# Expert groups whose tiles are already full run inside the last graph slots

## The chip, the cores and the metric

The kernel runs on one core of a Trainium2 chip. The metric is the device time of one execution in microseconds (us). PE is TensorE, PEld its weight loads, DVE is VectorE, ACT is ScalarE, POOL is GpSimd, SP is SyncE. A q behind an engine (PEq, SPq) is its queue of instructions and DMA issues.

## The reference, cut to what matters

`x` is 128 graphs of 128 nodes with 128 channels, 16,384 tokens; `adj` has one 128 x 128 mask for each graph.

```python
x = x + gnn(layernorm(x), adj)          # per graph: attention over its own nodes
#   logits = Ax + Ay + h a12 h^T; leaky_relu; where(adj > 0); softmax; elu(feat W1 + att feat W2)
x = x + ffn(layernorm(x))               # per token:
#   H = gelu(xf @ W1 + b1)                          128 -> 512
#   probs = softmax(H @ Wg + bg)                    8 experts
#   e = argmax(probs);  out = probs[e] * (H @ Wd[e] + bd[e])
```

Each token goes to one of eight experts, which only the first half of the ffn tells.

## The kernel before

**Stage 1** takes the graphs four at a time: 32 graph groups of 512 tokens, in software-pipelined slots. In slot t each engine works at several groups at once: PE makes `t_fT` and `t_g` of group t-1, `t_f2` and `t_lg` (logits) of t-2, `t_pT` and `t_hout` (attention output) of t-3, `t_xT` and `t_hid` (first ffn layer, for the routing alone) of t-5, `t_gcol`, `t_gate` and `t_rank` (expert and place of each token) of t-6. DVE adds the ranks to a running count `carry` (`d_route`, group t-7), and POOL scatters the group's 512 rows (the token, its probability, its mean and its deviation) into the DRAM scratch `rows` with four indirect DMAs (`send`, L424). Each expert has its own region in `rows`. POOL also takes both powers that a layernorm needs (`power`, L391 and L393): that of group t-4 is what DVE's `d_norm2` of slot t+1 waits for, and PE's `t_xT` waits for `d_norm2`.

**Between the stages** all counts must be final. DVE turns them into two tables of 136 entries (which row of `rows` a tile of 128 tokens starts at, and whose weights it takes), in about 15 dependent small instructions, four of them over 1,088 elements of one partition (L1161 to L1169). SP and ACT fill each expert's last tile with a block of padding rows (`pad`), wait for all scatters (`scratch_full`), and load the first rows.

**Stage 2** runs 34 expert groups of four tiles: SP loads the rows (`load_rows`), DVE normalizes (`c_norm`), PE transposes (`c_xT`, L658), ACT and DVE split the result into a high and a low part (`c_hi`, `c_lo`), PE makes the hidden layer again (`c_hid`, 12 matmuls of 512 columns, L569 to L571), ACT the gelu (L838), PE the expert's product (`c_y`, L690), DVE bias and scale (`c_bias`, `c_out`), and POOL scatters the result to `out` (`send_out`, L451).

Every engine runs its instructions in the order in which they are written; there are no loops left in the program (all slots are peeled), and the only thing that moves work against other work is a semaphore wait. So each engine's order in a slot, `slot` in stage 1 and `slot_c` in stage 2, is a list written by hand. Line numbers in rows are those of the kernel before.

Of the kernel before, what the change touches and what calls it, by code (L numbers as in the profile page):

```python
# [14 lines left out]
P = 128  # L15
# [9 lines left out]
class Group:  # L25


    def __init__(self, n, ring):
        self.n, self.ring = n, ring % RING
        self.two = self.ring % 2  # L30


def slots(eng, emit, n_groups, depth, peeled):

    looped = (n_groups - peeled) // RING * RING
    for t in range(peeled):
        emit(Group(t, t))
    if looped:
        with eng.Fori(peeled // RING, (peeled + looped) // RING) as k:
            for j in range(RING):  # L40
                emit(Group(k * RING + j, j))
    for t in range(peeled + looped, n_groups + depth):
        emit(Group(t, t))


def back(t, by, n_groups):

    n = t.n - by
    if isinstance(n, int) and not 0 <= n < n_groups:
        return None  # L50
    return Group(n, t.ring - by)


def after(eng, sem, g, ago=0, per=1, last=None):


    n = (g.n - ago + 1) * per
    if isinstance(n, int):
        if n <= 0:
            return  # L60
        if last is not None:
            n = min(n, last * per)
    eng.wait_ge(sem, n)  # L63


def build(nc, x, adj, g_w, g_a1, g_a2, g_a12, g_w1, g_w2, f_w1, f_b1, f_wg, f_bg, f_wd, f_bd, rows, out):
# [11 lines left out]
    DEPTH1, PEEL1 = 7, NG  # L78
    DEPTH2, PEEL2 = 4, NQ

    ctx = ExitStack()
    with ctx:  # L82
# [35 lines left out]
        tile_i = sb("tile_i", [P, NT], I32)  # L118
        tile_no = sb("tile_no", [P, NT])
# [5 lines left out]
        spare = sb("spare", [1, 256])  # L125
        turn = sb("turn", [1, RING])
        used_spare = [0]
# [78 lines left out]
        ps_rank = ps[:, B_SM, 128:128 + (TPG + 1) * NE].rearrange("p (t e) -> p t e", e=NE)  # L206

# [20 lines left out]
        tab = sem("tab")  # L228
        pads_ready = sem("pads_ready")
# [58 lines left out]
        def _(sp):  # L288
# [975 lines left out]
```

## Time and profile before

| | us |
|---|---|
| median of 3 runs (lowest, highest) | 682.2 (681.0, 683.38) |
| the profiled execution | 683.18 |
| its span, first to last instruction | 681.4 |
| PE busy, of the span | 603.5 (89%) |
| DVE, ACT, POOL busy | 512.5, 461.0, 404.7 |

The trace covers the span; the execution's own time is 1.8 us more. PE's first layer of slot 6 (`t_gcol`) starts at 53.4 us and that of slot 34 at 378.0, so a full stage-1 slot takes 11.59 us. PE's last instruction of stage 1 starts at 414.0, its first of stage 2 at 431.4, and a group of stage 2 takes 6.82 us. A matmul's end is modelled, so on PE the distance from one start to the next is what to read, not the duration.

### The profile page before, as it was taken

Reading aid. Unit: us, or ns where it says so; the run is one execution under the profiler, and the core shown is the slowest. Engines: PE = TensorE matmul, PEld = TensorE weight load, DVE = VectorE, ACT = ScalarE, POOL = GpSimd, SP = SyncE. Lnnn points to the kernel's source line nnn. Section 1 sums busy time; section 2 is a strip of 40 time slices with the busy share of each in tenths; the row PEclk is TensorE's granted clock in tenths of the full one; section 3 lists DMA queues with packets and bytes.
Section 4 is the critical chain, followed back from the end, with each engine's and each line's share of the span. In section 5 each row is a group of like instructions: output and inputs, shape, how many; then the busy total and the mean of one; then the engine's idle time right before and its main releaser. Section 6 shows DMA issues by size and latency. Waiting matters only on the chain. (4 is left out here: it accounts for less than half of the span.)

```text
span 681.4 us, 16076 instructions
## 1 busy us (share of the span) xinstructions
PE 603.5 (89%) x4170; PEld 497.9 (73%) x4170; DVE 512.5 (75%) x2132; ACT 461.0 (68%) x972; POOL 404.7 (59%) x553
## 2 busy tenths in 40 slices
PE   3879999999999999999999761499999999999993
PEld 2657777777777777777777540399999999899993
DVE  4688999999999999999999736356565655555651
ACT  1559999999999999999999851354545454535350
POOL 5132776767676767677676555035656565555566
PEclk9989999999999999999999976699999999999997
DMA  5531312121212213131210012213232333232320
GB/s 144 149 84 33 91 52 87 57 83 60 81 62 60 83 48 91 53 91 53 87 56 25 26 33 64 64 42 84 75 83 78 81 79 79 71 80 73 81 57 29
DMA packets 66346, 47.84 MB, mean 70 GB/s; under 512 B 9144, under 2 KB 60856, under 8 KB 66259
## 3 DMA queue, kind: packets, MB, share of 16 engines
q1 hardware_dynamic: 56626, 29.15, 16.1%
q0 software_dynamic: 8480, 17.13, 7.9%
q8 instruction: 38, 0.62, 0.4%
q10 hardware_dynamic: 1152, 0.54, 0.3%
q14 instruction: 50, 0.40, 0.2%
HBM read 29.13 MB, written 18.17 MB: 69 GB/s over the span
## 5 line engine op out<-in xcount | busy, mean ns | idle before, releaser
L424 POOL DMA_INDIRECT rows<-rowb,desti x128 | 140.3, 1096 | 105.3 <-DVE desti L1096 74.0
L838 ACT ACTIVATE hT<-ps,b1f 128x512 f32<-128x512 f32 x136 | 92.2, 690 | 121.0 <-PE ps L571 120.3
L451 POOL DMA_INDIRECT out<-xb,desti x136 | 132.6, 975 | 49.7 <-issue 49.1
L690 PE MATMUL ps<-wd,hT 128*128 x1088 | 126.9, 275 | 0.0
L690 PEld LDWEIGHTS ps<-wd,hT 128*128 128x128 f32 x1088 | 124.2, 192 | 0.1
L569 PE MATMUL ps<-xT_hi,w_hi 128*128 128x512 f32 x264 | 115.0, 436 | 7.2 <-ACT xT_hi L778 3.0
L571 PE MATMUL ps<-xT_lo,w_hi 128*128 128x512 f32 x264 | 105.8, 401 | 0.0
L570 PE MATMUL ps<-xT_hi,w_lo 128*128 128x512 f32 x264 | 105.7, 400 | 0.0
L787 ACT ACTIVATE hT<-ps,b1f 128x512 f32<-128x512 f32 x128 | 81.1, 693 | 1.4 <-PE ps L571 0.9
L1193 DVE TENSOR_TENSOR xT_lo<-ps,xT_hi 128x512 fp32r<-128x512 f32 x34 | 23.5, 691 | 66.0 <-PE ps L658 58.4
L569 PEld LDWEIGHTS ps<-xT_hi,w_hi 128*128 128x128 f32 x264 | 50.8, 192 | 23.5 <-issue 6.0
L1226 DVE SCALAR_TENSOR_TENSOR xb<-ps,rowb 128x128 f32<-128x128 f32 x136 | 38.3, 344 | 35.8 <-PE ps L690 35.8
L571 PEld LDWEIGHTS ps<-xT_lo,w_hi 128*128 128x128 f32 x264 | 50.7, 192 | 12.2
L570 PEld LDWEIGHTS ps<-xT_hi,w_lo 128*128 128x128 f32 x264 | 51.2, 194 | 7.9 <-issue 0.2
L749 ACT ACTIVATE relu<-ps,vcol 128x128 f32<-128x128 f32 x128 | 36.6, 369 | 23.1 <-PE ps L522 22.4
L549 PE MATMUL ps<-f,pT 128*128 128x128 f32 x256 | 49.5, 275 | 0.0
L761 ACT ACTIVATE pr<-lg,nmax 128x128 f32<-128x128 f32 x128 | 49.4, 390 | 0.1
L548 PE MATMUL ps<-w1g,fT 128*128 128x128 f32 x256 | 49.4, 275 | 0.0
L522 PE MATMUL ps<-fT,gT 128*128 128x128 f32 x256 | 47.1, 306 | 0.0
L787 ACT ACT_TABLE_LOAD x32 | 41.1, 1283 | 7.5 <-PE ps L571 4.2
L1182 DVE TENSOR_SCALAR xn<-rowb 128x128 f32<-128x128 f32 x136 | 38.8, 350 | 9.3 <-DMA rowb<-rows 9.2
L448 POOL TENSOR_TENSOR turn<-half 1x1 f32<-1x1 f32 x34 | 7.0, 206 | 65.1 <-DVE xb L1226 65.1
(147 smaller groups left out, 1345.1 us busy)
## 6 DMA issues: line engine op xcount, KB each, us to landing
rowb<-rows SPq DMA_DIRECT2D x132, 66.0 KB
xb<-x SPq DMA_DIRECT2D x32, 256.0 KB, 2.9
adjb<-adj SPq DMA_DIRECT2D x32, 256.0 KB, 3.3
out<-xb,desti POOLq DMA_INDIRECT x136, 2.3
rows<-rowb,desti POOLq DMA_INDIRECT x128, 2.3
bd<-L_ffn_bd SPq DMA_DIRECT2D x1, 512.0 KB, 5.6
rows<-padrow ACTq DMA_DIRECT2D x4, 66.0 KB, 1.8
rows<-padrow SPq DMA_DIRECT2D x4, 66.0 KB, 2.0
```

What stands on the lines that cost most here:

```text
L424: nc.gpsimd.indirect_dma_start(rows[:, :], bass.IndirectOffsetOnAxis(desti[:, g.ring, b:b + 1], 0), rowb[:, g.ring, b, :], None, bounds_ch ...
L451: nc.gpsimd.indirect_dma_start(out_rows[:, :], bass.IndirectOffsetOnAxis(ctok[:, q.ring, b:b + 1], 0), cout[:, q.ring, b, :], None, bounds ...
L522: m = nc.tensor.matmul(bank(B_L)[:, b, :], gT[:, g.two, b * P:(b + 1) * P], fT[:, g.ring, b * P:(b + 1) * P], start=False, stop=True)
L548: nc.tensor.matmul(bank(B_H)[:, b, :], fT[:, g.ring, b * P:(b + 1) * P], w1g[:], start=True, stop=False)
L549: m = nc.tensor.matmul(bank(B_H)[:, b, :], pT[:, g.two, b * P:(b + 1) * P], f2[:, g.ring, b, :], start=False, stop=True)
L569: nc.tensor.matmul(acc, w_hi, hi, start=True, stop=False)
L570: nc.tensor.matmul(acc, w_lo, hi, start=False, stop=False)
L571: return nc.tensor.matmul(acc, w_hi, lo, start=False, stop=True)
L690: m = nc.tensor.matmul(bank(B_Y + q.two)[:, b, :], chT[:, q.two, h, b * P:(b + 1) * P], wd[:, bass.ds(w * (NCH * C) + h * C, C)], start=(h ...
L761: nc.scalar.activation(pr[:, g.two, b, :], lg[:, g.two, b, :], ACT.Exp, bias=nmax[:, g.two, b:b + 1], accum_out=psumr[:, g.two, b:b + 1]). ...
L787: nc.scalar.activation(hT[:, g.two, h, :], ps[:, HID_BANK[h], :], ACT.Gelu, bias=b1f[:, h:h + 1]).then_inc(S["hid_ok"], 1)
L838: nc.scalar.activation(chT[:, q.two, h, :], ps[:, B_CHID + h, :], ACT.Gelu, bias=b1f[:, h:h + 1]).then_inc(C_["hid"], 1)
```

## The change

Stage 1 and stage 2 overlap. After 18 of the 32 graph groups (`GA`), whatever the routing, at least 64 tiles (`TA`) are full: 18 x 512 tokens less at most 127 left over for each expert. DVE now makes a first table for these 64 tiles inside slots 24 and 25 (`first_tiles`), and 16 expert groups (`QA`) can run from them. From slot 26 (`T0`) to slot 38 every slot is a `slot_both`: the graph work of slot t and, beside it, `c_norm` and `c_xT` of expert group t-26, `c_hid` of t-27, `c_y`, `c_out` and `send_out` of t-28. Slots 33 to 38 are those in which the graph pipeline drains. From slot 39 (`END1`) on only expert work is left, as before.

A table is now built with one tile per partition, so that its steps are a few elements long, and PE turns the column into a row (`tables`). The second table, for the other 72 tiles, is made by DVE at the end of slot 38 (`last_tiles`), after which SP writes the padding rows, four of them after its loads of slot 38 and four after those of slot 39; ACT no longer takes half of the padding and of the first loads. The expert work has its own SBUF tiles (`crow`, `cxn`, `chT`, ...) in place of those it shared with stage 1. PSUM has no free bank, so in shared slots the expert products go into the banks of stage 1 (`hid_bank`, `y_bank`), with waits on both sides: `t_lg` waits for `c_out` of the same slot, `c_xT` for `d_gate` 0, `t_xT` and `t_gate` for `c_lo` of the slot before.

The core of the diff:

```diff
-    DEPTH1, PEEL1 = 7, NG
-    DEPTH2, PEEL2 = 4, NQ
+    DEPTH1 = 7
+
+
+    GA = NG // 2 + 2
+    TA = (GA * N - NE * (P - 1)) // P // TPG * TPG
+    TB = NT - TA
+    QA = TA // TPG
+    T0 = GA + 8
+    END1 = NG + DEPTH1
+    SLOTS = T0 + NQ + 3
...
+        crow = sb("crow", [P, RING, TPG, ROW])
+        cxn, chT = sb("cxn", [P, 2, TPG, C]), sb("chT", [P, 2, NCH, N])
+        cx_hi, cx_lo = sb("cx_hi", [P, 2, N], F32R), sb("cx_lo", [P, 2, N], F32R)
+        cout = sb("cout", [P, RING, TPG, C])
+        ctok = sb("ctok", [P, RING, TPG], I32)
...
+        ps_tabs = (ps[0:1, B_SM, 0:TA], ps[0:1, B_SM, TA:2 * TA]), (ps[0:1, B_G, 0:TB], ps[0:1, B_G, TB:2 * TB])
...
+        def hid_bank(q, h):
+
+            return (B_HID + 1, B_G, B_L, B_HID)[h] if q + 1 + T0 < END1 else B_CHID + h
...
+        def y_bank(q):
+
+            return B_L if q + 2 + T0 < END1 else B_Y + q % 2
...
+        def first_full(eng):
+
+            for s in sent:
+                eng.wait_ge(s, 16 * TPG * GA // 2)
+            eng.wait_ge(row_tab_ok, 1)
...
-            pad(sp, range(0, NE, 2))
-            scratch_full(sp)
...
+                q = back(c_slot(t), -1, NQ)
...
+                if q.n == 0:
+                    first_full(sp)
+                if q.n == QA:
+                    scratch_full(sp)
                 after(sp, C_["out"], q, RING)
...
+            for n in range(SLOTS):
+                t = Group(n)
+                load_rows(t)
+                load(t)
+                if n == END1 - 1:
+                    pad(sp, range(0, NE // 2))
+                if n == END1:
+                    pad(sp, range(NE // 2, NE))
...
@@ POOL @@
             def slot(t):
                 send(t, range(TPG))
+                send_out(t)
...
@@ PE @@
+                after(pe, C_["out"], c_slot(t), 2)
...
+            def tables(k):
+
+                n = (TA, TB)[k]
+                pe.wait_ge(tcol_ok, k + 1)
+                nc.tensor.transpose(ps_tabs[k][0], tcol[0:n, 0:1], ident[0:n, 0:n])
+                nc.tensor.transpose(ps_tabs[k][1], tcol[0:n, 1:2], ident[0:n, 0:n]).then_inc(tabT_ps, 1)
...
+            def c_xT(t):
+                after(pe, C_["xn"], q)
+                after(pe, C_["x_lo"], q, 1)
+                if shared(t):
+                    after(pe, S["gsum_ok"], t, 6, last=NG)
...
+            def c_hid(t):
+                after(pe, C_["x_hi"], q)
+                after(pe, C_["x_lo"], q)
+                for h in range(NCH):
+                    if shared(t) and h == 0:
+                        pe.wait_ge(S["hid_ok"], min((t.n - 5) * NCH + 2, NG * NCH))
...
+                    if hid_before(q.n, h):
+                        pe.wait_ge(C_["hid"], hid_before(q.n, h))
+                    hidden(h, ps[:, hid_bank(q.n, h), :], cx_hi[:, q.two], cx_lo[:, q.two]).then_inc(C_["hid_ps"], 1)
...
+            def slot_both(t):
+                t_gcol(t)
+                t_xT(t)
+                c_y(t, c_experts(t))
+                t_f2(t)
+                t_fT(t)
+                t_pT(t)
+                t_hid(t, (0,))
+                t_hid(t, (1,))
+                t_lg(t)
+                t_g(t)
+                t_gate(t)
+                t_hid(t, (2, 3))
+                t_hout(t)
+                c_xT(t)
+                c_hid(t)
+                t_rank(t)
 
             def slot_c(t):
-                for h in range(NCH):
-                    c_hid(t, h)
+                c_hid(t)
                 experts = c_experts(t)
                 c_xT(t)
-                for b in range(TPG):
-                    c_y(t, experts, b)
-
-            slots(pe, slot_c, NQ, DEPTH2, PEEL2)
+                c_y(t, experts)
+                if t.n == END1:
+                    tables(1)
...
+            for n in range(T0):
+                slot(Group(n))
+            for n in range(T0, END1):
+                slot_both(Group(n))
+            stage_1_done()
+            for n in range(END1, SLOTS):
+                slot_c(Group(n))
...
@@ DVE @@
+            def step(ins):
+                done[0] += 1
+                ins.then_inc(tab, 1)
+                dve.wait_ge(tab, done[0])
...
+            def into_rows(k):
+
+                lo, hi = ((0, TA), (TA, NT))[k]
+                dve.wait_ge(tabT_ps, k + 1)
+                V.tensor_scalar(row_tab[:, lo:hi], ps_tabs[k][0], float(NE * REGION), None, ALU.min).then_inc(row_tab_ok, 1)
+                V.tensor_scalar(wd_tab[:, lo:hi], ps_tabs[k][1], float(NE - 1), None, ALU.min).then_inc(wd_tab_ok, 1)
...
+            def first_tiles(t, k):
+
+
+                if t.n != GA + 6 + k // 6:
+                    return
+                if k == 0:
+                    dve.wait_ge(S["carried"], GA)
+                    step(V.tensor_tensor(cnt[:], carry[:], region0[:], ALU.subtract))
+                    step(V.tensor_copy(cnti[:], cnt[:]))
+                if k == 1:
+                    step(V.tensor_scalar(cntj[:], cnti[:], 7, None, ALU.arith_shift_right))
...
+                if k == 3:
+                    V.tensor_scalar(gain[:], full[:], -float(P), float(REGION), ALU.mult, ALU.add)
+                    ends(full)
+                if k == 4:
+                    passed(gain)
+                if k == 5:
+                    V.scalar_tensor_tensor(tcol[:, 0:1], part_f[:], float(P), tst[:], ALU.mult, ALU.add).then_inc(tcol_ok, 1)
+                    step(V.tensor_tensor(left[:], full[:], incl[:], ALU.subtract))
+                if k == 6:
+                    into_rows(0)
...
+            def last_tiles(t):
+
+
+                if t.n == END1 - 1:
+                    dve.wait_ge(S["carried"], NG)
+                    V.tensor_copy(next_row[:], carry[:]).then_inc(pads_ready, 1)
+                    step(V.tensor_tensor(cnt[:], carry[:], region0[:], ALU.subtract))
...
+                    passed(gain2)
+                    V.tensor_tensor(tcol[:, 0:1], trow[:], tst[:], ALU.add).then_inc(tcol_ok, 1)
+                if t.n == END1:
+                    into_rows(1)
...
+            def slot_both(t):
                 d_norm2(t)
                 d_route(t, 0)
                 d_prob(t, 0)
...
                 d_route(t, 3)
                 d_probs(t)
                 d_x2(t)
-                d_v(t)
                 d_probs_n(t)
                 d_xlo(t)
+                c_out(t)
+                d_v(t)
                 d_f2(t)
                 d_stats2(t)
+                d_aggr2(t)
+                d_stats(t)
+                d_aggr(t)
+                c_norm(t)
+                d_mask(t)
+                d_gate(t, 0)
                 d_leaky(t)
-                d_aggr2(t)
-                if not filling:
-                    d_stats(t)
-                d_gate(t, 0)
-                if not filling:
-                    d_aggr(t)
                 d_gate(t, 1)
                 d_max(t)
                 d_gate(t, 2)
-                d_mask(t)
                 d_gate(t, 3)
+                c_bias(t, c_experts(t))
...```

Three places in the order, without times. The first is PE's head of a full slot: `t_gcol` and `t_xT`, then what follows them. Before:

```order
L600 MATMUL ps<-hT,wg 32x512 x4
L562 MATMUL ps<-ident,xn 128x128 x4
L506 MATMUL ps<-w2v,fT 128x129 x4
L521 MATMUL ps<-maskb,far 128x128
L522 MATMUL ps<-fT,gT 128x128
```

Now, in slot 28 to 32 (`wd_tab` is the table of weights, `wd,chT` the expert product, 16 such matmuls):

```order
L627 MATMUL ps<-hT,wg 32x512 x4
L583 MATMUL ps<-ident,xn 128x128 x4
L721 TENSOR_LOAD wd_tab
L737 ISA
L737 MATMUL ps<-wd,chT 128x128
...
L525 MATMUL ps<-w2v,fT 128x129 x4
L503 MATMUL ps<-ident,fn 128x128 x4
L553 MATMUL ps<-ident,pr 128x128 x4
L590 MATMUL ps<-xT_hi,w_hi 128x512
```

The expert product of group t-28 stands between `t_xT` and `t_f2`, and the logits (L521, L522) have moved behind the first two hidden chunks. The second place is POOL, from one scatter of rows to the next. Before:

```order
L424 DMA rows<-rowb,desti 132224x132 x4
L391 TENSOR_SCALAR ve<-rowb 128x4
L393 TENSOR_TENSOR rowb<-ve,half 128x4
L391 TENSOR_SCALAR ve<-mv 128x4
L393 TENSOR_TENSOR rstd<-ve,half 128x4
L401 TENSOR_SCALAR xb<-xb 128x512
```

Now:

```order
L443 DMA rows<-rowb,desti 132224x132 x4
L456 TENSOR_TENSOR turn<-half 1x1
L459 DMA out<-cout,ctok 16384x128 x4
L410 TENSOR_SCALAR ve<-rowb 128x4
L412 TENSOR_TENSOR rowb<-ve,half 128x4
L410 TENSOR_SCALAR ve<-mv 128x4
```

The power that `d_norm2` of the next slot waits for stands behind four more indirect DMAs. The third place is SP at the end of slot 38, where the padding was one block ahead of all row loads (`next_row` is where an expert's rows end, L353 and L354 a row load). Before:

```order
L322 DMA adjb<-adj 128x4x128
L276 TENSOR_LOAD next_row
L276 ISA x2
L277 ISA
L277 DMA rows<-padrow 128x132
```

Now:

```order
L354 DMA crow<-rows 128x132
L289 TENSOR_LOAD next_row
L289 ISA x2
L290 ISA
L290 DMA rows<-padrow 128x132
...
L353 TENSOR_LOAD row_tab
L353 ISA x2
L354 ISA
L354 DMA crow<-rows 128x132
```

Four blocks of padding stand between the loads of expert group 13 and those of group 14, and four more ahead of those of group 15.

## Rows read from the trace of the kernel before

**Rows 1.** Busy time by stretch: us, busy of each engine, PE clock, DMA.

```profile
240.00:340.00 100.00, 95.72 (x680) 74.51 (x673) 97.91 (x439) 93.65 (x220) 68.32 (x95) 1.00 0.24 72
400.00:440.00 40.00, 15.42 (x62) 10.86 (x62) 17.03 (x65) 11.91 (x18) 14.49 (x16) 0.62 0.22 60
520.00:600.00 80.00, 79.14 (x561) 71.85 (x561) 47.39 (x162) 35.67 (x56) 47.70 (x58) 1.00 0.30 79
```

**Rows 2.** Timeline of PE, a stage-1 slot: start, us, line, op, idle before.

```profile
251.16 1.07 PE L600 MATMUL ps<-hT,wg 128*32 128x512 f32 x8
252.66 1.06 PE L506 MATMUL ps<-w2v,fT 128*128 128x129 f32 x8
...
254.88 0.60 PE L483 MATMUL ps<-ident,fn 128*128 128x128 f32 x4
255.96 0.66 PE L533 MATMUL ps<-ident,pr 128*128 128x128 f32 x4 [0.48 <-DVE pr L964]
...
258.07 1.02 PE L493 MATMUL ps<-fT,pair 128*128 128x512 f32 x2
...
260.76 0.38 PE L548 MATMUL ps<-w1g,fT 128*128 128x128 f32 x2
...
285.91 1.06 PE L600 MATMUL ps<-hT,wg 128*32 128x512 f32 x8
```

**Rows 3.** Timeline of PE, a group of stage 2.

```profile
550.20 0.48 PE L569 MATMUL ps<-xT_hi,w_hi 128*128 128x512 f32 x1
...
553.09 0.61 PE L658 MATMUL ps<-ident,xn 128*128 128x128 f32 x4
553.53 3.74 PE L690 MATMUL ps<-wd,hT 128*128 x32
557.02 0.47 PE L569 MATMUL ps<-xT_hi,w_hi 128*128 128x512 f32 x1
```

**Rows 4.** Timeline of ACT, the gelus of a stage-2 group.

```profile
551.24 2.73 ACT L838 ACTIVATE hT<-ps,b1f 128x512 f32<-128x512 f32 x4 [3.60 <-PE ps L571]
```

**Rows 5.** Timeline of ACT, the head of a stage-1 slot.

```profile
250.35 1.28 ACT L796 ACT_TABLE_LOAD   x1
```

**Rows 6.** Timeline of DVE, a stage-1 slot.

```profile
251.91 0.18 DVE L1072 TENSOR_REDUCE gs<-ge 128x4 f32<-128x32 f32 x1
...
255.82 0.68 DVE L1025 TENSOR_TENSOR xT_lo<-ps,xT_hi 128x512 fp32r<-128x512 f32 x1
```

**Rows 7.** Timeline of POOL: scatter and power of stage 1, a scatter of stage 2.

```profile
255.32 1.54 POOL L424 DMA_INDIRECT rows<-rowb,desti  x1 [2.25 <-DVE desti L1096]
257.17 0.97 POOL L424 DMA_INDIRECT rows<-rowb,desti  x1 [0.30 <-issue]
...
261.06 1.10 POOL L393 TENSOR_TENSOR rowb<-ve,half 128x4 f32<-128x4 f32 x1
...
454.16 0.97 POOL L451 DMA_INDIRECT out<-xb,desti  x1 [0.30 <-issue]
```

**Rows 8.** Timeline of PE between the stages.

```profile
431.35 1.09 PE L658 MATMUL ps<-ident,xn 128*128 128x128 f32 x4 [17.13 <-DVE xn L1182]
```

**Rows 9.** Timeline of DVE between the stages.

```profile
415.15 0.16 DVE L1153 TENSOR_TENSOR cnt<-carry,region 128x8 f32<-128x8 f32 x1
...
416.71 0.17 DVE L1160 TENSOR_SCALAR gain<-ntile 128x8 f32<-128x8 f32 x1
...
430.09 1.11 DVE L1182 TENSOR_SCALAR xn<-rowb 128x128 f32<-128x128 f32 x4 [7.26 <-DMA rowb<-rows]
```

**Rows 10.** Timeline of the DMA issues between the stages.

```profile
426.71 3.56 ACTq L820 DMA_DIRECT2D rowb<-rows  x4
```

**Rows 11.** Timeline of SP between the stages.

```profile
416.27 3.83 SPq L277 DMA_DIRECT2D rows<-padrow  x4
```

**Rows 12.** Timeline of PE and POOL at the end.

```profile
663.38 7.31 PE L690 MATMUL ps<-wd,hT 128*128 x64
678.07 0.97 POOL L451 DMA_INDIRECT out<-xb,desti  x1 [0.30 <-issue]
```

More of the change, by code:

```diff
@@ L25, with __init__ @@
 class Group:
[L28 to L43, printed above, removed]
+    def __init__(self, n):
+        self.n, self.ring, self.two = n, n % RING, n % 2
 def back(t, by, n_groups):
     n = t.n - by
-    if isinstance(n, int) and not 0 <= n < n_groups:
-        return None
-    return Group(n, t.ring - by)
+    return Group(n) if 0 <= n < n_groups else None
 def after(eng, sem, g, ago=0, per=1, last=None):
[L57 to L63, printed above, removed]
+    n = g.n - ago + 1
+    if last is not None:
+        n = min(n, last)
+    if n > 0:
+        eng.wait_ge(sem, n * per)
 def build(nc, x, adj, g_w, g_a1, g_a2, g_a12, g_w1, g_w2, f_w1, f_b1, f_wg, f_bg, f_wd, f_bd, rows, out):
@@ L176, in build @@
         ntile = sb("ntile", [P, NE])
+        full = sb("full", [P, NE])
+        left = sb("left", [P, NE])
+        room = sb("room", [P, NE])
+        taken = sb("taken", [P, NE + 1])
+        skip = sb("skip", [P, 1])
         upn = sb("upn", [P, NE, NE])
@@ L320, in load @@
                     sp.dma_start(xb[:, 3], x_g[3]).then_inc(x_in[3], 16)
                 after(sp, S["mask_ok"], g, 2)
[L322 to L324 removed]
+                sp.dma_start(adjb[:, g.two], adj_g[g.n]).then_inc(adj_in[g.two], 16)
+                if g.n > 0:
                     load_weights(g.n)
[L327 removed]
@@ new lines, in c_y @@
+            def c_y(t, experts):
+                q = back(c_slot(t), 2, NQ)
+                if q is None:
+                    return
+                after(pe, C_["hid"], q, 0, NCH)
+                if y_before(q.n):
+                    pe.wait_ge(C_["out"], y_before(q.n))
+                if shared(t):
+                    after(pe, S["leaky_ok"], t, 3, last=NG)
+                for b in range(TPG):
+                    for h in range(NCH):
+                        m = nc.tensor.matmul(bank(y_bank(q.n))[:, b, :], chT[:, q.two, h, b * P:(b + 1) * P],
+                                             wd[:, bass.ds(experts[b] * (NCH * C) + h * C, C)], start=(h == 0),
+                                             stop=(h == NCH - 1))
+                    m.then_inc(C_["y_ps"], 1)
@@ L843, in slot_c @@
                 c_hi(t)
-            slots(act, slot_c, NQ, DEPTH2, PEEL2)
+            for n in range(T0):
+                slot(Group(n))
+            for n in range(T0, END1):
+                slot_both(Group(n))
+            for n in range(END1, SLOTS):
+                slot_c(Group(n))
         @block.vector
@@ new lines, in c_norm @@
+            def c_norm(t):
+                q = back(c_slot(t), 0, NQ)
+                if q is None:
+                    return
+                dve.wait_ge(rows_in[q.ring], 16 * TPG * (q.n // RING + 1))
+                after(dve, C_["xT_ps"], q, 2)
+                for b in range(TPG):
+                    m = V.tensor_scalar(cxn[:, q.two, b, :], crow[:, q.ring, b, 0:C], crow[:, q.ring, b, MEAN:MEAN + 1],
+                                        crow[:, q.ring, b, RSTD:RSTD + 1], ALU.subtract, ALU.mult)
+                m.then_inc(C_["xn"], 1)
```

465 lines of the change are left out of this document (250 added, 215 removed).

## Prediction

> **What bounds the kernel now.** I read the busy times by stretch first, then PE's timeline through one slot of each stage, then what stands between the stages, and last the engines that the shared slots will load.
>
> By stretch [rows 1], stage 1 has no slack anywhere: DVE is busy 97.9 of 100 us, PE 95.7, ACT 93.7. A slot takes 11.58 us (three slots from 251.16 to 285.91 [rows 2]). PE's one idle piece in it is 0.48 us before `t_pT`, put down to DVE, so PE itself needs 11.58 - 0.48 = 11.1 us. In stage 2 PE is busy 79.1 of 80 us and the others half: a group takes PE 557.02 - 550.20 = 6.82 us, which is 2.89 for the hidden layer, 0.44 for the transposes and 3.49 for the expert product [rows 3]. Between them, from 400 to 440 us, PE works 15.4 of 40 us, at a granted clock of 0.62, that is partly at 1.2 GHz [rows 1]; the longest piece is 17.13 us in which PE waits for the first rows [rows 8]. So there is little to win by mixing full slots, and the drain, the tables and the refill to win around them.
>
> **Shared slots 28 to 32, five of them.** PE has 11.1 + 6.82 = 17.9 us of work. The others by the same shares [rows 1]: DVE 0.979 x 11.58 + 0.592 x 6.82 = 15.4, ACT 10.8 + 3.0 = 13.9, POOL 7.9 + 4.1 = 12.0. All lie below PE, so PE sets the slot if no wait gets in between. Apart, the two cost 18.4, so only 0.5 us is won per slot. Two loops could hold PE up.
>
> The first runs PE, ACT, DVE, PE. With 0 as the start of `t_gcol`, the last gelu of `c_hid` ends at 0.7 (in stage 2 the four end at 553.97, 0.88 after the hidden layer's last pass gives way to the transposes at 553.09, and `t_rank` takes 0.2 of that [rows 3, 4]). Then ACT loads its table, 1.28 [rows 5], and makes the gate's exponential: DVE can go on at about 2.3. From there to the end of `xT_lo` DVE took 256.50 - 251.91 = 4.6 [rows 6], less 0.15 for `d_v`, which moves behind: 6.75. PE wants `xT_lo` for `t_hid` at 1.0 + 0.5 + 3.5 + 0.9 + 0.5 + 0.5 = 6.9. It just holds. `c_out`, 1.1 us more, ends at 7.9; the logits want it at 8.4.
>
> The second runs over POOL. From the first scatter to the end of the power is 262.16 - 255.32 = 6.84 [rows 7]; the new scatter of `out` between them is four of 0.97 + 0.30 and about 0.4 to start: 5.5. So `d_norm2` is free 12.35 us after `desti`, which by the first loop stands at 4.5: at 16.9, 1.0 ahead of the next slot. `t_xT` wants `d_norm2`, 1.05 long, at 18.9. This also holds, by 0.9.
>
> The registers that PE and DVE load from the table ahead of an expert product I cost at nothing, since PE still has `t_gcol`'s 1.0 us to run; without that cover it would be some tenths a slot. I take 17.9 for the slot: 5 x 17.9 = 89.5. From below it is 15.4, where DVE would bind; from above 20.2, worked out below.
>
> **Slots 26 and 27** have only the first steps of the expert work. DVE binds at 11.6 + 1.05 + 0.6 = 13.2, then PE at 11.1 + 0.44 + 2.89 = 14.4: 27.6.
>
> **Tables, first part.** 18 small dependent steps go into DVE's slots 24 and 25. Such steps follow each other in 0.22 us (1.56 us for seven [rows 9]): 4.0, where DVE has no slack. One of them waits for PE's two transposes, and SP puts the first four row loads, 4.4 us at 1.1 each [rows 10], ahead of the load of `x` for slot 25. I take 5; from below 0, from above 8.
>
> **The drain, slots 33 to 38.** PE's work falls as the graph parts leave: `t_fT` and `t_g` from slot 33 (0.5 + 0.9), `t_f2` and `t_lg` from 34 (2.2), `t_pT` and `t_hout` from 35 (0.6 + 1.8) [rows 2]. That leaves 16.5, 14.3, 11.9, 11.9, and 8.4 and 6.8 for slots 37 and 38. But POOL's loop doesn't shrink: 12.35 plus `d_norm2` to `desti`, 2.5 without `d_norm`, is 14.9. So `t_xT` of slots 35 and 36 waits, 1.9 and 2.8. In slots 37 and 38 `c_xT` waits for `c_norm`, which on DVE stands behind `c_out`, which waits for `c_y`: 2.1 and 3.1. The sum is 16.5 + 14.3 + 13.8 + 14.7 + 10.5 + 9.9 = 79.7; without those waits 69.8, with a us more in each 86.
>
> **Tables, second part, and the padding.** DVE's 16 steps, 3.5 us, stand beside PE's `c_hid`, and the rows of expert group 16 aren't wanted until slot 42, so the tables cost nothing: three groups of 6.82 cover them. If that cover is gone, the old wait of up to 17.13 [rows 8] is the price. What I do charge is SP. Its padding waits for `pads_ready`, at 1.4 before slot 39, then takes four issues of 1.17 [rows 11], then the loads of group 14, 4.4, and 2.2 to land (the rows of the first group were there at 430.09; the last of their issues was the second of a row that began at 426.71 with 1.07 from one to the next [rows 9, 10]). `c_norm` of group 14 comes at 9.9 in place of 8.6, and group 15, behind four more blocks, at 19.1 in place of 16.7. I take 4 us in all; 0 to 8.
>
> **Stage 2 alone, from slot 39.** 23 expert products, 22 hidden layers and 21 transposes are left: 23 x 3.49 + 22 x 2.89 + 21 x 0.44 = 153.1. Then, as before, from PE's last end (670.7) to the end of the span (681.4) 10.7 us, in which POOL scatters the last groups [rows 12].
>
> **The sum.** Slot 26 starts at 285.9 [rows 2] + 5 = 290.9. Plus 27.6, 89.5 and 79.7: slot 39 at 487.7. Plus 4, 153.1 and 10.7: a span of 655.5 against 681.4. The profiled execution is 1.8 longer than its span, 657.3; the median of the runs shown is 1.0 below the profiled one: **656 us**.
>
> **A rule on the port.** In the trace the first scatter of a slot takes 1.54 us, and the others 0.97, while DVE is busy 98% of the time [rows 1, 7]; in stage 2 each takes 0.97. The Trainium skill, SBUF — State Buffer, "Who interferes with whom", says that DVE and GpSimd share one port pair as an exclusive lock, and that the POOL queue's DMAs stand still while DVE holds it. By that rule all eight scatters of a shared slot might pay; by the rows one does. The first is the slower rival below.
>
> **A rule on PE's slack.** Weight loads are busy 74.5% in stage 1 and 89.8% in stage 2 [rows 1]. The Trainium skill, Perfetto Trace Analysis, "Identifying the Most-Contended Engine", calls matmul busy time a bad measure and weight loads a good one. By the rows of starts PE needs 11.1; by that reading 11.58 x 0.745 / 0.898 = 9.6, and the sum would be the lower rival's.
>
> **Rivals.** (a) The weave slips: the first loop has 0.15 us of room at `t_hid` and 0.5 at `t_lg`. If each hand-over costs some tenths more than I read, five slots of 19.5 and a us more in each drain slot give 656 + 8 + 6 = 670. For it: four engines are within 14% of PE's time. Against it: in stage 1, with less room, PE loses 0.48 a slot.
>
> (b) POOL becomes the bound, and the change is slower. Place: the way from `desti` to `d_norm2`. If each scatter takes 1.54 + 0.30, eight take 14.7; with start and power 16.5, plus 3.7 from `d_norm2` to `desti`: a slot of 20.2, and 19.2 in the drain. That is 5 x 2.3 for slots 28 to 32; 2.7 + 4.9 + 5.4 + 4.5 for slots 33 to 36; and about 4 where POOL's lag reaches the output: 656 + 11.5 + 17.5 + 4 = 689. It decides from about 1.5 us per scatter and gap. Against it: three of four scatters in the full stage-1 slot took 0.97.
>
> (c) PE has more slack than its starts show. With 9.6 for its graph work the slot is 16.4: 656 - 7.5 - 3 = 645. Against it: I find no gap between its starts.
>
> (d) The overlap doesn't happen: the first table or the first 64 tiles come late, the expert work of slots 26 to 28 waits in PE's order and holds the graph work with it. Three slots of 6 us at most: 674. Against it: the scatters of group 17 are issued in slot 24, and slot 26 is the first to read.
>
> **How the numbers follow.** Forecast 0.58, its own range 648 to 664; (a) 0.20; (b) 0.08; (c) 0.07; (d) 0.03; the rest, 0.04, between (a) and no change. 644 to 674 leaves out (b) and little else. A difference under 0.3%, about 2 us, can't be told from none. Faster: 0.58 + 0.20 + 0.07 + 0.03 and half of the rest, less some of (a)'s tail: 0.88; the same 0.03; slower 0.09.
>
> **What would show it.** Right: `t_gcol` starts 17 to 19 us apart in slots 28 to 32; no idle piece over 5 us on PE after 285; a granted clock of 1.0 throughout; `t_xT` waiting on POOL's power only from slot 35 on; two short waits of `c_xT` for rows behind the padding. Wrong: slots of 20 us with POOL busy in all of them (b), slots of 19 to 20 with many short idle pieces on PE (a), or a wait of PE after slot 39 for the second table.

## The result, and the profile after

The changed kernel takes 670.1 us (median of 4 runs, 669.7 to 671.2) against 682.2 (4 runs): a ratio of 0.983, with a 95% interval of 0.981 to 0.984. It is faster, by 12 us (1.7%) and not by the 26 of the forecast. The profiled execution has a span of 667.9 us at a mean granted clock of 0.981.

By the terms of the forecast's sum, with the start of `t_gcol` (L627) as the start of a slot:

| term (us) | forecast | measured |
|---|---|---|
| start of slot 26 | 290.9 | 289.4 |
| slots 26 and 27 | 27.6 | 30.3 |
| slots 28 to 32 | 89.5 | 88.4 |
| slots 33 to 38 | 79.7 | 85.1 |
| slot 39 to PE's last end, with the padding | 157.1 | 157.4 |
| PE's last end to the end of the span | 10.7 | 17.2 |
| span | 655.5 | 667.9 |

Three terms were too small: by 2.7, 5.4 and 6.5 us. Busy time of the changed kernel by stretch (us, then PE, PEld, DVE, ACT, POOL with counts, PE clock, DMA): slot 27; slots 28 to 32; 36; 37; 39 to 41; the rest up to PE's end. It answers to [rows 1].

```profile
302.37:319.75 17.38, 14.65 (x99) 11.09 (x95) 15.97 (x65) 14.28 (x31) 8.20 (x12) 1.00 0.23 63
319.75:408.19 88.44, 88.21 (x640) 73.26 (x636) 73.50 (x315) 71.19 (x151) 58.84 (x76) 1.00 0.26 71
...
454.27:470.53 16.26, 13.71 (x85) 11.08 (x82) 8.24 (x34) 9.48 (x15) 10.73 (x15) 0.90 0.19 54
470.53:483.89 13.36, 10.38 (x69) 8.16 (x66) 6.46 (x30) 7.07 (x11) 7.75 (x10) 0.87 0.24 57
...
493.28:516.86 23.58, 21.23 (x147) 18.48 (x146) 12.83 (x50) 11.34 (x19) 11.17 (x13) 1.00 0.34 93
516.86:650.70 133.84, 133.30 (x943) 121.11 (x941) 76.46 (x266) 60.17 (x94) 79.82 (x98) 1.00 0.26 72
```

In the five full shared slots PE is busy 88.21 of 88.44 us and the others have slack: the weave holds. PE's timeline through one of them (start, us, line, op), to set beside [rows 2, 3]:

```profile
355.29 1.07 PE L627 MATMUL ps<-hT,wg 128*32 128x512 f32 x8
356.29 0.66 PE L583 MATMUL ps<-ident,xn 128*128 128x128 f32 x4
356.78 3.74 PE L737 MATMUL ps<-wd,chT 128*128 x32
360.36 1.06 PE L525 MATMUL ps<-w2v,fT 128*128 128x129 f32 x8
...
369.35 0.60 PE L686 MATMUL ps<-ident,cxn 128*128 128x128 f32 x4
...
372.80 1.06 PE L627 MATMUL ps<-hT,wg 128*32 128x512 f32 x8
```

372.80 - 355.29 is 17.51, and no row has an idle piece before it: both loops of the forecast held. The weight loads are busy 73.26 of 88.44 us here, 83%, with no slack left on PE. The Trainium skill's Perfetto Trace Analysis, "Identifying the Most-Contended Engine", would read slack from that share; here the starts were right, and rival (c) fell.

GpSimd in the same slot, which answers to [rows 7]:

```profile
360.57 1.41 POOL L443 DMA_INDIRECT rows<-rowb,desti  x1 [3.52 <-DVE desti L1192]
...
364.83 0.98 POOL L443 DMA_INDIRECT rows<-rowb,desti  x1 [0.30 <-issue]
...
366.16 1.17 POOL L459 DMA_INDIRECT out<-cout,ctok  x1 [0.16 <-issue]
...
370.20 0.97 POOL L459 DMA_INDIRECT out<-cout,ctok  x1 [0.30 <-issue]
...
371.55 1.05 POOL L412 TENSOR_TENSOR rowb<-ve,half 128x4 f32<-128x4 f32 x1
```

Only the first scatter of each four is long here, 1.41 and 1.17 us; rival (b) wanted 1.54 for all eight. DVE is busy 83% of these slots (73.50 of 88.44). The lock of the Trainium skill's SBUF — State Buffer, "Who interferes with whom", which that section ties to DVE's 2-port modes and to DVE's second SBUF input against GpSimd's reads, doesn't show as a stretch of every scatter.

**Where slots 33 to 38 lost time.** In slot 36 GpSimd's power stands behind four scatters of finished rows, DVE's `xn` waits for it, and PE for `xn`:

```profile
455.34 1.05 POOL L412 TENSOR_TENSOR rowb<-ve,half 128x4 f32<-128x4 f32 x1
...
456.43 1.12 DVE L1110 TENSOR_SCALAR xn<-rowb 128x128 f32<-128x128 f32 x4 [2.52 <-POOL rowb L412]
...
457.60 1.00 PE L583 MATMUL ps<-ident,xn 128*128 128x128 f32 x4 [2.27 <-DVE xn L1110]
```

That wait was forecast, with 2.8 us. What follows it was not. Stretches of slots 36 and 37:

```profile
454.27:458.00 3.73, 1.46 (x14) 0.56 (x12) 1.54 (x9) 2.18 (x3) 2.40 (x5) 0.97 0.13 40
458.00:462.00 4.00, 4.00 (x24) 4.00 (x23) 1.35 (x5) 1.07 (x2) 2.21 (x3) 0.60 0.05 17
462.00:466.00 4.00, 3.99 (x27) 3.20 (x25) 2.47 (x10) 1.75 (x2) 2.58 (x4) 1.00 0.15 51
...
478.00:482.00 4.00, 4.00 (x13) 3.26 (x14) 2.71 (x11) 2.54 (x4) 3.26 (x4) 0.57 0.55 114
```

Behind each of the two waits PE works at a granted clock of 0.60 and 0.57, for the most part at 1.2 GHz. So these two waits are paid twice. In slots 37 and 38:

```profile
475.40 1.13 DVE L1326 SCALAR_TENSOR_TENSOR cout<-ps,crow 128x128 f32<-128x128 f32 x4 [1.76 <-PE ps L737]
...
476.44 1.11 DVE L1277 TENSOR_SCALAR cxn<-crow 128x128 f32<-128x128 f32 x4
...
477.90 0.78 PE L686 MATMUL ps<-ident,cxn 128*128 128x128 f32 x4 [2.10 <-DVE gsum L1135]
...
483.89 3.83 PE L737 MATMUL ps<-wd,chT 128*128 x32 [0.89 <-ACT chT L902]
...
488.81 1.11 DVE L1277 TENSOR_SCALAR cxn<-crow 128x128 f32<-128x128 f32 x4
...
489.97 0.66 PE L686 MATMUL ps<-ident,cxn 128*128 128x128 f32 x4 [2.24 <-DVE cxn L1277]
```

`cxn` and the gate's sum stand behind `c_out` on DVE. The forecast (2.1 and 3.1) had `cxn` alone; in slot 37 it is the gate's sum, `gsum`, that ends PE's wait. The 0.89 for `c_y` is new. Behind the 2.24 of slot 38 the clock stayed at 1.00.

**The close.** GpSimd's last scatter, and what SyncE waits for at the end of the changed kernel (us in total, times, longest):

```profile
658.08 0.97 POOL L459 DMA_INDIRECT out<-cout,ctok  x1 [0.30 <-issue]
```

```profile
SPq L72 <- PEq L72: 7.4, 1, 7.4
```

and the same wait in the kernel before:

```profile
SPq L82 <- PEq L82: 1.0, 1, 1.0
```

From PE's end to the end of the last scatter it is 8.4 us in both kernels. From there to the end of the span it is 8.8 us in the changed one and 2.4 before [rows 12]. In that time only GpSimd's closing drain is open, an instruction of its sequencer that the timeline leaves out and that the view of a line shows (duration in ns as least, median and most, then the first and last start in us), changed and before:

```profile
L72 POOLq DRAIN  x1: 13582/13582/13582, 654.0 to 654.0; - x1
```

```profile
L82 POOLq DRAIN  x1: 7170/7170/7170, 674.0 to 674.0; - x1
```

It ends 8.58 us behind the last scatter, before 2.16. The rows of SyncE put the wait down to PE's queue, which had ended by 650.7. The last of the DMAs' packets starts at 659.8 (before: 679.8), and SyncE's own wait for all landings ends at 660.2 (680.2 before), so the rows are out, and it is not their landing.

### The profile page after: what moved, and what is told of

It reads as the page before. It is cut to its first block and busy times, and to the rows that moved or that the text cites. A ratio compares the mean times of both kernels' runs of the same rounds, so it can differ in the third digit from the quotient of the medians.

```text
span 667.9 us, 16009 instructions
## 1 busy us (share of the span) xinstructions
PE 604.0 (90%) x4174; PEld 497.0 (74%) x4174; DVE 509.0 (76%) x2154; ACT 463.9 (69%) x974; POOL 401.1 (60%) x551
## 3 DMA queue, kind: packets, MB, share of 16 engines
q0 software_dynamic: 8480, 17.13, 7.7%
## 5 line engine op out<-in xcount | busy, mean ns | idle before, releaser
L443 POOL DMA_INDIRECT rows<-rowb,desti x128 | 139.3, 1089 | 122.9 <-DVE desti L1192 93.7
L459 POOL DMA_INDIRECT out<-cout,ctok x136 | 134.4, 988 | 45.3 <-issue 45.3
L902 ACT ACTIVATE chT<-ps,b1f 128x512 f32<-128x512 f32 x136 | 91.2, 689 | 78.8 <-PE ps L592 77.8
L737 PE MATMUL ps<-wd,chT 128*128 x1088 | 129.0, 278 | 0.9 <-ACT chT L902 0.9
L737 PEld LDWEIGHTS ps<-wd,chT 128*128 128x128 f32 x1088 | 125.6, 194 | 2.9 <-issue 2.7
L875 ACT ACTIVATE hT<-ps,b1f 128x512 f32<-128x512 f32 x128 | 81.4, 691 | 0.4
L1326 DVE SCALAR_TENSOR_TENSOR cout<-ps,crow 128x128 f32<-128x128 f32 x136 | 38.3, 345 | 34.8 <-PE ps L737 34.8
L590 PE MATMUL ps<-cx_hi,w_hi 128*128 128x512 f32 x136 | 57.3, 421 | 0.3 <-ACT chT L902 0.3
L590 PE MATMUL ps<-xT_hi,w_hi 128*128 128x512 f32 x128 | 56.7, 443 | 1.1 <-ACT hT L875 0.8
L591 PE MATMUL ps<-cx_hi,w_lo 128*128 128x512 f32 x136 | 54.4, 400 | 0.0
L1288 DVE TENSOR_TENSOR cx_lo<-ps,cx_hi 128x512 fp32r<-128x512 f32 x34 | 23.5, 691 | 39.3 <-PE ps L686 36.4
L591 PE MATMUL ps<-xT_hi,w_lo 128*128 128x512 f32 x128 | 50.7, 396 | 0.0
L592 PE MATMUL ps<-xT_lo,w_hi 128*128 128x512 f32 x128 | 50.6, 396 | 0.0
L569 PE MATMUL ps<-f,pT 128*128 128x128 f32 x256 | 50.0, 278 | 0.0
L1110 DVE TENSOR_SCALAR xn<-rowb 128x128 f32<-128x128 f32 x128 | 36.7, 350 | 13.1 <-POOL rowb L412 12.1
```

The source lines that it names most:

```text
L443: nc.gpsimd.indirect_dma_start(rows[:, :], bass.IndirectOffsetOnAxis(desti[:, g.ring, b:b + 1], 0), rowb[:, g.ring, b, :], None, bounds_ch ...
L459: nc.gpsimd.indirect_dma_start(out_rows[:, :], bass.IndirectOffsetOnAxis(ctok[:, q.ring, b:b + 1], 0), cout[:, q.ring, b, :], None, bounds ...
L569: m = nc.tensor.matmul(bank(B_H)[:, b, :], pT[:, g.two, b * P:(b + 1) * P], f2[:, g.ring, b, :], start=False, stop=True)
L590: nc.tensor.matmul(acc, w_hi, hi, start=True, stop=False)
L591: nc.tensor.matmul(acc, w_lo, hi, start=False, stop=False)
L592: return nc.tensor.matmul(acc, w_hi, lo, start=False, stop=True)
```

## Experiments

In all kernels that build on the changed one, "PE's path" is from the start of slot 28 to PE's last end, 330.9 us in the changed kernel. The start of slot 24, which no edit touches, lies between 259.5 and 264.1 us in the runs, so whole times of one run differ by that much for no reason of the edit.

**VectorE's order in slots 37 and 38.**

```
+            def slot_late(t):
+                c_norm(t)
...
+                d_gate(t, 0)
+                c_out(t)
```

> Only VectorE's order in slots 37 and 38 is changed: the expert group's normalization (c_norm) first, and the gate's sum ahead of the rows that leave (c_out). In the changed kernel TensorE waits 2.10 us in slot 37 (for gsum) and 2.24 us in slot 38 (for cxn), both behind c_out on VectorE. Theory A (VectorE's order makes these waits): both fall under 0.5 us, slot 39 starts 3.3 to 4.3 us earlier against slot 36's start, and the time falls by about as much, to about 666.5. Rival B (the chain of gelus and table loads on ScalarE sets the pace of these slots): TensorE waits as long, now for the gelus (c_y) or for x_hi, and the time stays within 1 us of 670. The close of the program (last scatter's end on GpSimd to the end of the span: 8.8 us changed, 2.4 before) is not touched: 8.8 by a cause that lies in the program, anything between 2 and 9 if it goes by where the end falls in time.

Measured 667.6 us (ratio to before 0.979, 0.976 to 0.982); PE's path 329.1, 1.8 less. Slot 37, and the first part of the expert product behind it:

```profile
470.45:481.47 11.02, 8.99 (x70) 6.96 (x66) 6.31 (x30) 7.08 (x11) 6.02 (x8) 1.00 0.19 53
```

```profile
481.40:484.90 3.50, 3.43 (x19) 3.44 (x20) 0.92 (x8) 1.46 (x2) 2.79 (x5) 0.63 0.24 73
```

A for slot 37: 11.02 us for 13.36, of which PE's busy time alone fell from 10.38 to 8.99, at a clock of 1.00 for 0.87. In slot 38 the wait of 2.24 went, but `c_y` now waits 1.4 for the gelus and then runs at 0.63: B. Another 1.2 was lost behind the start of slot 39, at the padding.

**GpSimd's power ahead of the scatters of finished rows.**

```
                 send(t, range(TPG))
-                send_out(t)
                 power(t, 4, "stats2", "var_eps2", ve2, ...
+                send_out(t)
```

> Only GpSimd's order is changed: the power for the second normalization goes ahead of the four scatters of finished rows in every slot. In the changed kernel VectorE's xn waits for that power in 8 slots (11.1 us) and TensorE's xT behind it 0.54, 1.29 and 2.27 us in slots 34, 35 and 36. Theory A (the scatters ahead of the power are the cause): these waits fall under 0.3 us each, slot 37 starts 3 to 4 us earlier, time about 666.5. Rival B (power waits for the statistics on VectorE anyway, or the scatters, now later, hold up the next slot's row scatters and through them nothing that TensorE sees): under 1 us of gain. Rival C: the scatters wait behind the power and cout's ring or the rows' scatters come late; 1 to 3 us slower. The close of the program stays 8.8 us if it lies in the program.

Measured 664.1 us (0.976, 0.973 to 0.978); PE's path 324.3, 6.7 less. Slots 35 and 36:

```profile
440.38:452.80 12.42, 12.13 (x86) 9.41 (x82) 9.66 (x42) 9.88 (x16) 8.09 (x11) 1.00 0.21 55
452.80:465.12 12.32, 12.04 (x85) 9.47 (x82) 7.72 (x33) 9.37 (x15) 9.31 (x12) 1.00 0.25 72
```

A, and more than the waits: slot 36 is 16.26 - 12.32 = 3.9 us shorter, 2.27 of wait and 13.71 - 12.04 = 1.7 of clock.

**Half of the padding on ScalarE's queue.**

```
-                if n == END1:
-                    pad(sp, range(NE // 2, NE))
...
+                if n == END1:
+                    pad(act, range(NE // 2, NE))
```

> Only the second half of the padding's DMAs goes from SyncE's queue to ScalarE's, as in the kernel before. In the changed kernel TensorE's c_xT waits 0.17 us in slot 40 and 1.84 us in slot 41 for rows whose loads stand behind the padding on SyncE. Theory A (the queue behind the padding is late): the wait of slot 41 goes, slots 39 to 42 take 2 us less, time about 668. Rival B: ScalarE's four issues (about 3.6 us in the kernel before) hold up its gelus and cost TensorE as much: within 0.5 us. For the close of the program: the kernel before had DMAs on ScalarE's queue and the changed one none; if that decides, the close is 2.4 us here and the time falls by 6 more, to about 662; if not, it stays 8.8 us.

Measured 666.6 us (0.978, 0.975 to 0.980); PE's path 329.5, 1.4 less. PE's waits of slots 39 to 42, 2.3 us in the changed kernel, came down to this one:

```profile
PE ps L684 <- DVE cxn L1277: 0.3, 1, 0.3
```

A: from the start of slot 39 to PE's last end it is 3.4 us less (154.05 for 157.41). The path as a whole gained less, since slot 38, which this edit doesn't touch, took 1.5 more; changed kernel and this one:

```profile
483.89:493.28 9.39, 7.14 (x48) 6.41 (x49) 5.79 (x28) 3.84 (x5) 6.35 (x9) 1.00 0.13 44
```

```profile
485.56:496.44 10.88, 8.63 (x48) 7.50 (x49) 7.04 (x35) 5.11 (x7) 7.17 (x11) 0.85 0.14 45
```

PE's wait for `cxn` is 2.24 us in the one and 2.25 in the other, and the same 48 matmuls run behind it at a granted clock of 1.00 in the one and partly at 1.2 GHz in the other. ScalarE's queue has nothing to do with the close, which is 8.8 again.

**`cx_lo` behind the next slot's normalization, slots 26 to 28.**

```
                 d_norm2(t)
+                if T0 < t.n < T0 + 3:
+                    c_lo(Group(t.n - 1))
```

> Only VectorE's order in slots 26 to 28 is changed: the expert group's cx_lo of slots 26 and 27 goes behind the next slot's first normalization (xn). In the changed kernel slot 27 takes 17.4 us against 14.4 forecast: TensorE waits 1.39 us for xn, 0.68 for fn and 0.66 for pr, and xn stands on VectorE behind cx_lo, which waits for ScalarE's cx_hi and TensorE's c_xT of the slot before. Theory A (cx_lo at the end of slot 26 holds up slot 27): slot 27 takes 15 us, time about 668. Rival B (VectorE is full in slots 26 and 27, 27.9 us busy of 30.3, and its work only moves): slot 27 stays over 16.5 us, time within 0.7 us. The close of the program stays 8.8 us if it lies in the program.

Measured 669.7 us (0.984, 0.982 to 0.986). Slot 27 took 17.39: A as I put it fell. PE's waits in it:

```profile
PE ps L553 <- DVE pr L1060: 0.9, 1, 0.9
PE ps L503 <- issue: 0.7, 1, 0.7
PE ps L583 <- DVE cx_lo L1288: 0.5, 1, 0.5
PE ps L525 <- DVE carry L1185: 0.4, 1, 0.4
```

`xn` is no longer waited for, `cx_lo` itself is, since `t_xT` writes the bank that `cx_lo` reads. So the loop is the suspect, not one instruction in it.

**`c_xT` ahead of `t_hout`, slots 26 and 27.**

```
+                if t.n < T0 + 2:
+                    c_xT(t)
                 t_hout(t)
```

> Only TensorE's order in slots 26 and 27 is changed: the expert group's transposes (c_xT) go ahead of t_hout (1.8 us of matmuls). In the changed kernel slot 27 takes 17.38 us with 2.7 us of waits at its start (xT, fn, pr). Theory A (c_xT at the end of slot 26 makes cx_hi, cx_lo, then xn and the gate's table load late, a loop through three engines that no expert product covers there): slot 27 takes 15 to 16 us. Rival B (VectorE is full in slots 26 and 27, 27.9 of 30.3 us): slot 27 stays above 16.8 us.

One run, 665.6 us. Slot 27:

```profile
301.89:317.71 15.82, 14.59 (x100) 11.05 (x96) 15.10 (x64) 12.55 (x30) 8.21 (x12) 1.00 0.27 69
```

A: 1.56 us less; a VectorE that was full at 17.38 would not have allowed it. At 15.10 of 15.82 us it nearly is full now. PE's path was also 2.0 less, of which I claim nothing: 1.4 of it is slot 36, where PE's wait for `xn` is 2.25 us again but the granted clock behind it stayed at 1.00 in this run:

```profile
451.95:466.77 14.82, 12.28 (x85) 9.47 (x81) 8.01 (x34) 9.47 (x15) 10.32 (x14) 1.00 0.21 60
```

**No overlap.** T0 = 39, with the second table's steps called from VectorE's plain slots.

> The changed kernel with the overlap taken out again: T0 = 39, so the expert groups begin behind the last graph slot; the tables in two parts, the tiles of their own and the early loads stay. Theory A (the overlap of slots 26 to 38 brings most): the old seam's wait of 17 us shrinks to the pipeline's fill, the first table still costs 5, time 672 to 678, so 3 to 8 above the changed kernel with its close of 8.8 us. Rival B (the tables and the early rows bring all, the overlap nothing): 668 to 671. The close of the program (last scatter's end on GpSimd to the end of the span): 2.4 us if the interleaving of the two kinds of scatters makes it 8.8, 8.8 if it lies in the program's other parts.

Measured 679.3 us (0.996, 0.994 to 0.998), a little over A's range: the new seam has waits of 5.6 and 3.4 us for `cxn`.

```profile
PE ps L686 <- DVE cxn L1277: 9.0, 2, 5.6
```

```profile
SPq L72 <- PEq L72: 1.0, 1, 1.0
```

So the tables and the early rows alone bring under 3 us (1.7 against the kernel before in the same runs) and the overlap 9, and the overlap brings the long close with it.

**What the close is not.** The kernel before with two semaphores more:

```
+        more = [sem(f"more{i}") for i in range(2)]
```

> The kernel before with two more semaphores, which nothing uses (the changed kernel has two more, so that its last scatters signal other numbers). Theory S (the close of 8.8 us in the changed kernel goes with the number of semaphores): close 8.8 us, time 688. Rival (it goes with something else): close 2.4 us, time 682.

One run, 681.9 us, close 2.4. And GpSimd's two instructions put back, with three of the orders above:

```
+            nc.gpsimd.iota(tile_i[:], pattern=[[1, NT]], ...
+            nc.gpsimd.tensor_copy(tile_no[:], tile_i[:])
```

> Three changes of order together (the late VectorE order, GpSimd's power first, half of the padding on ScalarE's queue), and two preparing instructions on GpSimd put back that the kernel before had and the changed one lacks (an iota and a cast of 136 numbers, read by nobody), so that GpSimd's program is as long as before. Theory A (the three gains add): slots 37 to 39 and the padding each lose their waits, TensorE's end 6.6 + 2.4 + 2 us earlier than in the changed kernel against slot 28's start; time 659.5 with a close of 8.8 us. Rival B (they overlap, the chain through ScalarE's tables and gelus remains): 662 to 664. For the close: 2.4 us, and so 653, if it goes by the length of GpSimd's program; 8.8 if not.

Measured 659.4 us (0.968, 0.965 to 0.971), PE's path 319.1, 11.8 less; close 8.8 us. The three gains add: 1.8 + 6.7 + 1.4, and 1.9 more. In slot 38 `c_y` again waits 1.4 us but now runs at a granted clock of 1.00 (0.63 in the run with VectorE's order alone), and the slot takes 6.9 us for 8.5. Neither count is the cause of the close.

**Later overlap, and the scatters swapped.** T0 = 33; and

```
+                send_out(t)
                 send(t, range(TPG))
-                send_out(t)
```

> The changed kernel with the overlap begun later, T0 = 33 in place of 26, so that finished rows leave from slot 35 on: the two kinds of scatters alternate in 4 slots in place of 11. Theory L (each alternation adds to the close of the program): close 2.4 + 6.4 x 4 / 11 = 4.7 us. Theory S (any alternation, or the state of the queue that it leaves, adds a fixed piece): 8.8 us. Theory N (other parts of the overlap make it): 2.4 us. The time lies between the changed kernel's 670 and the 679 without overlap.

> The changed kernel with GpSimd's two kinds of scatters the other way round in each slot: the finished rows first, then the graph's rows. For the close: if it goes by the order of the last alternation or by the state that the queue is left in, it is another number than 8.8, most likely 2.4; if every overlap gives it, 8.8. For the time: the power for xn comes behind desti's scatters as before, but the out scatters now wait for the expert product of the slot, so the row scatters come 3 to 5 us later in a slot: 2 to 20 us slower than 670 in the shared slots.

One run each: 673.8 us with a close of 1.9, and 695.5 with one of 8.5. So it is not one piece per alternation of the two kinds of scatters. Swapped, the row scatters wait for the expert product, and the slots from 29 on take 18 to 22 us: worse than I had put it.

**All four changes, without and with a drain.**

```
+                if n == 45:
+                    nc.gpsimd.drain()
```

> The four changes of order together without the drain. If the gains add: 659.35 (three of them) less 1.6 (slot 27) = 657.7, close 8.8. Rival: the gain of slot 27 is given back later (ScalarE, VectorE): 659.

> All four changes of order together (VectorE's late order, GpSimd's power first, half of the padding on ScalarE's queue, c_xT early in slots 26 and 27), and a drain instruction on GpSimd in slot 45, where all row scatters are out and GpSimd is busy about 4 of 6.8 us a slot. Theory A (the close holds something that GpSimd owes from the overlap and can pay earlier): the drain takes 6 to 9 us there, the scatters behind it catch up, the close is 2.4 us, the time about 651.5. Rival B (what is owed is paid at the end only): the drain is short and the close stays 8.8, time 657.7.

Without the drain 657.7 us (0.964, 0.962 to 0.966), as added up. With it 654.4 (0.961, 0.958 to 0.963): the drain ended 7.9 us behind its last scatter, and the closing one still took 5.3. Neither A nor B: something is owed, and 64 scatters later some of it is owed again. The trace of the kernel before adds to this. Inside the 29th group of scatters, and again inside the 61st, GpSimd stands still for 1.8 and 2.0 us over the usual 0.30; the first:

```profile
391.29 1.10 POOL L424 DMA_INDIRECT rows<-rowb,desti  x1 [3.29 <-DVE desti L1096]
394.53 0.97 POOL L424 DMA_INDIRECT rows<-rowb,desti  x1 [2.14 <-issue]
```

These stalls stand behind the 113th and the 241st scatter, there, in its copy with two semaphores more and in the kernel without overlap, the three with the close of 2.4. With T0 = 33 and the close of 1.9 they stand behind the 113th and the 253rd. The changed kernel has neither, only a gap of 0.97 in all behind the 217th. The kernels with GpSimd's power first have one behind the 113th, 1.3 over the usual gap.

**Drains at three places, and one in the kernel before.** The drain above behind slots 41, 50 and 57; and, nothing overlapped,

```
+                if q.n == 20:
+                    nc.gpsimd.drain()
```

> The four changes of order together, and three drains on GpSimd, behind the scatters of slots 41, 50 and 57. In the run with one drain in slot 45 that drain ended 7.9 us behind the last scatter and the closing one, 64 scatters later, 5.3; in the kernel before the closing one comes 23 scatters behind a stall inside a group of scatters and takes 2.2. Theory D (a drain takes about 1 us and 0.065 us for each scatter since the queue was last cleared): about 8 in slot 41, 3.4 in slot 50 (36 scatters), 2.9 in slot 57 (28), 2.1 at the end (16 or 20), time 657.7 - 6.4 = 651.3. Rival X (a drain's length has nothing to do with that count): each 5 to 9, GpSimd falls behind, no gain or a loss against 654.4.

> The kernel before, nothing overlapped, with one drain on GpSimd behind expert group 20, that is 100 scatters behind the stall that stands inside the 29th group of scatters. Theory D (0.065 us for each scatter since the queue was last cleared, interleaved or not): that drain ends 7 to 8 us behind its last scatter, the stall at the 241st scatter goes, and the closing drain, 52 scatters later, takes about 4.4 in place of 2.2: time 684. Theory I (only the interleaving of two kinds of scatters makes a drain long): about 2.2 us in both places, time 682.

The kernel before, one run, 682.6 us. GpSimd's rows around its drain, and SyncE's wait at the end:

```profile
588.85 0.97 POOL L451 DMA_INDIRECT out<-xb,desti  x1 [0.30 <-issue]
598.25 0.18 POOL L448 TENSOR_TENSOR turn<-half 1x1 f32<-1x1 f32 x1 [8.44 <-DVE xb L1228]
```

```profile
SPq L82 <- PEq L82: 3.1, 1, 3.1
```

The drain ended 8.25 us behind its last scatter, the stall behind the 241st was gone, and the closing drain took 4.3: D, without any overlap. With the three drains the four orders take 653.1 us (0.957, 0.954 to 0.959), with drains of 6.6, 3.0, 2.8 and 1.8 us and this at the end:

```profile
SPq L72 <- PEq L72: 0.6, 1, 0.6
```

The close fell by 6.8 us and the time by 4.6, for the 6.4 expected; part of the difference is that slot 28 of the profiled run starts 1.1 us later than in the one without drains.

Drain time by scatters since the last of these stalls or drains, where there is one within 100: 11: 1.7; 16: 1.8; 23: 2.2; 28: 2.8; 36: 3.0; 52: 4.3; 64: 5.3; 71: 6.6; 87: 7.9; 99: 8.3. In the other runs it lies further back, and the closing drain is no longer for it: 8.6 with 151 scatters (GpSimd's power first, the three orders, the four orders, all with a stall behind the 113th alone), and 8.6, or 8.3 with the scatters swapped, with 264 and no such stall at all (the changed kernel and what keeps its order of power and scatters). So the drain grows up to some 100 scatters, and no run shows it growing beyond. That scatters are what counts isn't shown either: by all of GpSimd's instructions since then (13, 20, 28, 35, 45, 65, 80, 108, 128, 128) the ten lie within 0.3 us of a straight line, by scatters within 0.5. PE's path is 319.5 with the three drains and 319.4 without: in stage 2 GpSimd's slack takes them.

## Why the prediction was wrong

- **Shared slots 28 to 32: right.** 88.4 for 89.5, PE full, clock 1.0, no wait for the second table. PE's waits for `xn` were 0.2 us in slots 29 and 33 and 0.5 in slot 34, a slot earlier than I put them. Rivals (b), (c) and (d) fell. Rival (a)'s 670 is the measured time by chance: its short idle pieces in every shared slot are not there.
- **The first table: right. Stage 2 with the padding: right in the sum.** Slots 24 and 25 took 28.4, 5.2 over two plain ones, for 5. Slot 39 to PE's last end took 157.4 for 157.1, in part by luck: PE's waits behind the padding are 0.17 and 1.84, 2.0 of the 4 charged, and the rest took 155.4 for 153.1.
- **The step that failed most: "Then, as before, from PE's last end (670.7) to the end of the span (681.4) 10.7 us".** It was 17.2. I carried the close over as a constant of the program. It is GpSimd's drain, whose length grows with what GpSimd issued since its last long stall or drain (a drain of 8.25 in the kernel before too, without any overlap). In the kernel before such a stall stands 23 scatters ahead of the end and the drain takes 2.16; in the changed kernel none does, and its 8.58 is the most that any run shows. Three drains put in earlier brought the close down to 2.0. Why the stall behind the 241st is gone from the changed kernel stays open: the kernel with all four orders has one behind the 113th, none later, and a close of 8.8 all the same.
- **Slots 33 to 38, where the graph pipeline drains: the mechanism was right, the size was not.** By slot they took 16.6, 15.5, 14.0, 16.3, 13.4 and 9.4 us for 16.5, 14.3, 13.8, 14.7, 10.5 and 9.9. The four waits came in the slots where they were put, 1.29, 2.27, 2.10 and 2.24 in slots 35 to 38 for 1.9, 2.8, 2.1 and 3.1, though in slot 37 it was for the gate's sum and not for the normalized rows. The missing term is the clock behind them, which I had put at 1.0 throughout: 1.4 in slot 36 by the run with `c_xT` early (1.7 by the one with the power first) and 1.4 in slot 37, some 3 of the 5.4. It is no fixed price: with the same wait and no low clock slot 36 took 14.8 for the forecast's 14.7. `c_y` behind ScalarE's table load and gelus is 0.9 more, and slot 34, with waits of 0.54 and 0.28 that I hadn't put there, 1.2 over.
- **Slots 26 and 27: PE's sum, where a loop binds.** I checked the loop PE, ACT, DVE, PE only for slots with an expert product. Without its 3.5 us PE wants `xn`, `fn` and `pr` that much earlier, and `c_xT` at the end of the slot before makes them late; putting it earlier gave 1.56 of the 2.7 back. I had sized VectorE's work too small there as well: it is busy 15.10 us in slot 27 of that run, more than the 14.4 that I took from PE's sum and than the 13.2 that I had for VectorE with the first expert steps.

## What to carry to other kernels

The end of a program is a stretch with a limit of its own: where indirect DMAs are issued from GpSimd, see how long its last drain takes behind the last of them, and put drains where GpSimd has slack. A wait of 2 us on TensorE cost up to 1.7 more in clock here, though not in every run, so waits in a thinning stretch are worth reordering: four changes of order and queue and three drains took this kernel from 670.1 to 653.1 us. Check each loop again in the slots where its cover isn't there yet, or no longer.

## What the runs showed of the hardware

- A drain on GpSimd took from 1.7 us, 11 scatters behind its last long stall or drain, to 8.3 us, 99 behind it, and 8.3 to 8.6 us with 151 or 264; a stall of 1.3 to 2.0 us over the usual gap inside a group of scatters seems to clear the same debt. What the debt is, no run shows.
- Waits of PE of 2.27 and 2.10 us were followed by stretches at a granted clock of 0.60 and 0.57, mostly at 1.2 GHz. The same place in the program didn't decide it: slot 36's wait was followed by 1.00 with `c_xT` early, and slot 38's, 1.00 in the changed kernel, by a slot at 0.85 with half of the padding on ScalarE's queue. A wait of 1.4 us was followed by 0.63 in one kernel and by 1.00 in another. What decides it, no run shows.
